# Two row normalisations of a graph network, spaced further apart in the queues of the engines

## The chip, the cores and the metric

The kernel runs as one program on one core of a Trainium2 chip. The metric is the device time of one execution in microseconds (us). Three timed runs of the kernel before gave 3067.92, 3071.25 and 3078.20 us; their median, 3071.25 us, is the number to compare with. The engines are called PE (TensorE, matrix products and transposes), PEld (its weight loads), DVE (VectorE), ACT (ScalarE), POOL (GpSimd, here almost only gathers and scatters) and SP (SyncE, here only the issue of DMAs). Each engine works through its own queue strictly in order, and a waiting instruction holds everything behind it on that engine.

## The reference

Two graph networks run one after the other over 50,000 nodes with 128 features; 12,500 edges join them. Cut to what matters:

```
def cheb(h, W, b):                      # L0
    agg = segment_sum((h * dinv)[src], dst)
    return concat([h, -(agg * dinv)]) @ W + b
h = tanh(cheb(x, W1, b1))
for _ in range(3): h = tanh(cheb(h, W2, b2))
x = layernorm(x + cheb(h, W3, b3))      # rows of 128, eps 1e-5

h = x                                   # L1
for i in range(3):
    e   = edge_attr @ Wl[i] + bl[i]
    agg = segment_sum(relu(h[src] + e), dst)
    h   = leaky_relu((h + agg) @ W[i] + b[i], 0.01)
x = layernorm(x + h)
```

Only nodes that some edge enters get anything from `agg`. For all others the networks are plain dense layers.

## The kernel before, in words

**Dense work and sparse work.** All 50,000 nodes go through the dense layers as if no edge came in, in 49 pairs of blocks of 512 nodes. `dense(k, l, q)` is layer `l` of the first network for block `q` of pair `k`, `gin(k, sub, q)` is a step of the second network: sub 0 turns the rows (PE L1048, copy on ACT L1302), subs 1 to 3 are a product (PE L1058), a bias (ACT L1306) and a leaky ReLU (DVE L1740), sub 4 turns the block back (PE L1053) and adds the input (DVE L1745). Separately, the 12,500 edges, sorted by destination, form 25 blocks of 512 slots that pass through the same layers *with* their messages. These eight sparse phases are called L1 to L4 (hidden), L5 (the fifth layer), and G1, G2, G3 (the second network). A sparse block `b` of G3 is gathered by POOL (`gather`, L924), turned and summed with its edge attributes on PE (L1232, L1234), passed through a ReLU (ACT L1325), scanned along the edges (DVE L1760), multiplied (PE L1058 into `pc`), given bias and leaky ReLU (ACT L1387, DVE L1789), turned back and added to its input (DVE L1812, into the tile `last_rows`). An attribute copy for the next block (ACT L1436, `state_hi`) stands behind it. At the very end POOL scatters the 25 blocks of `last_rows` over the rows of the output (`scatter`, L929), in 100 indirect DMAs, four to a block. Scatter `b` waits until its rows are normalised and until the dense pairs that write the same rows are stored (`pairs_out`, counted up by SP in `out_done`, L804).

**The order of work** is written by a planner. `whole_plan` lays out one list of pieces of work, and each engine issues its part of every piece in the list's order. From pair 35 on two pairs are taken together (`couple_slot`, 20 steps for two pairs, so four streams); the phase G3 is spread over the first 80 of the 140 steps and the last 60 steps (`TAIL_SLOTS`) have no sparse work beside them.

**Norms.** Normalising is done in small pieces that `with_norms` drops between the others. `norm1` and `norm2` belong to the dense pairs, `norm_slots` to the sparse rows of the two phases that end a network, L5 and G3. `norm_slots(ph, m, i)` is step `i` of group `m`. A group is 2 blocks in L5 and 4 blocks in G3, so there are 13 and 7 groups. Step 0 is 8 or 16 `bn_stats` on DVE (L1649), steps 1 to 14 are one or two tiny DVE operations each (mean, variance and a Newton iteration for the inverse root, L1652 to L1659 and L1630 to L1637), each waiting for the one before it, and step 15 makes `s_shift` (L1718). Then `scale_rows(ph, r)` rescales block `r` on ACT with four activations (L1442), and `store_scaled` (L887) stores it, in L5 only; in G3 that piece is empty. `norm2` has the same steps, ends in `d_shift` (L1692) and scales on ACT as well (L1422, `scale_out`).

**Pace.** After each piece of the kinds `dense`, `gin`, `split_x`, `in`, `agg_split`, `state_split`, `new` and `rows` one step of `norm1` and `norm2` is put, and three of `norm_slots`. When the piece `norm_slots` of a block comes up, which it does for every block, all steps of an earlier group that are still waiting are put at once: the flush. The first product of dense layer 1 waits for `w2_in`, the first of layer 2 for the split weights.

Of the kernel before, what the change touches and what calls it, by code (L numbers as in the profile page):

```python
# [37 lines left out]
NORM_STEPS = 4 + 2 + 3 * NEWTON  # L38


L1, L2, L3, L4, L5, G1, G2, G3 = range(8)
# [135 lines left out]
def z_before(k):  # L177


    return k - 1 if k >= FIRST - 1 else k - 2 if k > 1 else None  # L180


def together(k):

    if k < COUPLED:
        return [k]
    k -= (k - COUPLED) % 2
    return [k, k + 1]


def y_before(k):

    if k < EARLY:
        return k - 2 if k > 1 else None
    return k - 4 if k >= EARLY + 4 else max([j for j in range(EARLY) if j % 2 == k % 4], default=None)


def with_norms(plan):


    steps = {"norm1": [], "norm2": [], "norm_slots": []}
    out = []

    def put(what, count):
        out.extend(steps[what][:count])
        del steps[what][:count]

    def pending(what, k):
        return bool(steps[what]) and k is not None and steps[what][0][1] <= k

    def begin(what, at):
        put(what, None)
        if what != "norm_slots":
            k, = at
            pairs = together(k) if what == "norm2" else [k]
            scaled = what == "norm2" and k >= EARLY
            steps[what] = [(what, k, i) for i in range(NORM_STEPS + (1 if scaled else 2))]
            steps[what] += [("scale_out", p, q) for p in pairs for q in range(2)] if scaled else []
            if what == "norm1":
                steps[what].append(("store_y", k))  # L220
            else:
                steps[what] += [("out_done", p) for p in (together(k - 1) if k else [])]
                steps[what] += [("store_out", p) for p in pairs]
            return
        ph, b = at
        if ph not in NORMED or (b + 1) % GROUP[ph] and b + 1 < BLOCKS:
            return
        m = b // GROUP[ph]
        steps[what] = [(what, ph, m, i) for i in range(NORM_STEPS + 1)]
        for r in range(m * GROUP[ph], b + 1):  # L230
            steps[what] += [("scale_rows", ph, r), ("store_scaled", ph, r)]

    for piece in plan:
        what, *at = piece

        if (what == "turn_z" and pending("norm1", z_before(at[0]))) or (what == "load_y" and pending("norm1", at[0])) or (what == "gather" and at[0] == G1):
            put("norm1", None)
        if what == "load_y" and pending("norm2", y_before(at[0])):
            put("norm2", None)
        if what == "gather" and at[0] == G1:  # L240
            put("norm_slots", None)
        if what in steps:
            begin(what, at)
            continue
        out.append(piece)
        if what in ("dense", "gin", "split_x", "in", "agg_split", "state_split", "new", "rows"):
            put("norm1", 1)
            put("norm2", 1)
            put("norm_slots", 3)
    for what in steps:  # L250
        put(what, None)
    return out


def whole_plan():
# [34 lines left out]
    for slot, _ in slots[-TAIL_SLOTS:]:  # L290
        plan += slot
    plan = with_norms(plan) + [("out_done", k) for k in together(last)]

    return plan + [("scatter", b) for b in range(BLOCKS)]
# [16 lines left out]
def gnn_kernel(nc, x, x_turned, src, dst, attr_t, w1, b1, w2, b2, w3, b3, wl, bl, wg, bg, out):  # L311
# [5 lines left out]
    with ctx:  # L317
# [3 lines left out]
        def sem(name):  # L321
            return ctx.enter_context(nc.semaphore(name))
# [7 lines left out]
        def wait(eng, s, count):  # L330
            if count > 0:
                eng.wait_ge(s, count)
# [161 lines left out]
        w1_in, w2_in, weights_in = sem("w1_in"), sem("w2_in"), sem("weights_in")  # L494
# [121 lines left out]
        def dense_blocks(k):  # L616
            if k == PAIRS - 1:
                return [(0, DT, DR), (1, TAIL_T, TAIL_R)]
            return [(0, DT, DR), (1, DT, DR)]
# [19 lines left out]
        def split_layers(k):  # L639
            return SPLIT_FIRST if k < FIRST else SPLIT_LATER  # L640


        def low_count(k, l, q):
            before = len(SPLIT_FIRST) * min(k, FIRST) + len(SPLIT_LATER) * max(k - FIRST, 0)
            return 2 * before + 2 * split_layers(k).index(l) + q + 1
# [383 lines left out]
        def _(pe):  # L1029
# [26 lines left out]
            def product(to, weights, moving, cols, begin=True, end=True):  # L1056
                for i, (w, m) in enumerate(zip(weights, moving)):
                    last = pe.matmul(to[:, 0:cols], w, m, start=begin and i == 0,  # L1058
                                     stop=end and i == len(weights) - 1)
                return last  # L1060
# [4 lines left out]
            def dense(k, l, q):  # L1065
                _, tiles, rows = dense_blocks(k)[q]
                c = tiles * rows
                outs = 2 if l < 4 else 1
                f = lambda i: slice(i * P, (i + 1) * P)
                if (k, l, q) == (0, 1, 0):  # L1070
                    pe.wait_ge(w2_in, 48)
                if (k, l, q) == (0, 2, 0):
                    pe.wait_ge(weights_split, 4)
                    pe.wait_ge(weights_in, 64)
                if l == 0:
                    begun["dense"] = k + 1
                    pe.wait_ge(x_split, 2 * k + q + 1)
                    wait(pe, z_ready, 2 * (k - 1) + q + 1)
                    if begun["gin"] > EARLY:

                        pe.wait_ge(z2_ready, 2 * (begun["gin"] - 1) + q + 1)
                    for i in range(2):
                        if i and k >= FIRST:
                            pe.wait_ge(z_evac, 2 * (k - 1) + q + 1)
                        last = product(mm[q][i], [w1_hi[:, f(i)], w1_lo[:, f(i)], w1_hi[:, f(i)]],
                                       [x_hi[q][:, 0:c], x_hi[q][:, 0:c], x_lo[q][:, 0:c]], c)
                elif l in split_layers(k):
                    w_hi, w_lo = (w2_hi, w2_lo) if l < 4 else (w3_hi, w3_lo)
                    pe.wait_ge(h_ready, 8 * k + 2 * (l - 1) + q + 1)
                    for i in range(outs):  # L1090
                        product(mm[q][i], [w[:, r, f(i)] for r in range(2) for w in (w_hi, w_lo)],
                                [high[q][:, r, 0:c] for r in range(2) for _ in range(2)], c, end=False)
                    pe.wait_ge(h_low, low_count(k, l, q))
                    for i in range(outs):
                        last = product(mm[q][i], [w_hi[:, r, f(i)] for r in range(2)],
                                       [low[q][:, r, 0:c] for r in range(2)], c, begin=False)
                else:
                    w = w2_s if l < 4 else w3_s
                    pe.wait_ge(h_ready, 8 * k + 2 * (l - 1) + q + 1)
                    for i in range(outs):  # L1100
                        last = product(mm[q][i], [w[:, r, f(i)] for r in range(2)],
                                       [h_t[q][:, r, 0:c] for r in range(2)], c)
                last.then_inc(layer_mm if l < 4 else y_mm, 1)
# [111 lines left out]
            def come_in(ph, b):  # L1215
# [34 lines left out]
                turn(pb, scaled[q][:, :, D:2 * D], ST, SR).then_inc(turned, 1)  # L1250

            run(prep=prep, dense=dense, turn_z=turn_z, gin=gin, mm=mm_block, back=back, **{"in": come_in})

        @block.scalar
# [588 lines left out]
```

## Time and profile before

| | kernel before |
|---|---|
| median of three timed runs | 3071.25 us |
| profiled execution, its own time | 3070.99 us |
| its span | 3069.2 us |
| PE / DVE / ACT / POOL busy | 91% / 62% / 65% / 45% |
| phase L5, its row norms | 2181 to 2360 us |
| phase G3, its row norms | 2761 to 2978 us |
| last matmul | near 3034 us |

A profile shows start and duration of each instruction; idle time just before one, and what ended it, stands in brackets. A busy share is an average over a whole run. The last fifth is different from the rest of this kernel: there PE is idle a good part of the time, and its granted clock falls.

### The profile page before, as it was taken

To read this page: it belongs to the slowest core of one execution; us is meant where nothing else is said; L and a number is where in the kernel's file an instruction comes from. 1 tells how busy PE (TensorE), PEld (TensorE's weight loads), DVE (VectorE), ACT (ScalarE), POOL (GpSimd) and SP (SyncE) were. 2 spreads that over 40 slices of the span, in tenths; PEclk is the share of its full clock that TensorE was granted. 3 is DMA by queue.
4 is the path that set the end of the run, shared out by engine and by line. 5 is a ranking of instruction groups with operands and counts; after the bars stand their busy time and mean duration, and the time that the engine had idled before them with its cause. 6 is when DMAs were issued, how large, how long until landed. Compare 5 with 4: busy or idle time off the path is not lost. (4 is left out here: it accounts for less than half of the span.)

```text
span 3069.2 us, 37703 instructions
## 1 busy us (share of the span) xinstructions
PE 2780.1 (91%) x11458; PEld 1843.9 (60%) x11458; DVE 1917.0 (62%) x4968; ACT 1981.7 (65%) x3457; POOL 1366.0 (45%) x1339
## 2 busy tenths in 40 slices
PE   8789999999999999999999998999776998997754
PEld 5556666666666655577767776878443554553322
DVE  4787666666666643366646664665786656676665
ACT  5446666666556577677767776776565886775564
POOL 0006777777770000043424333442553654746476
PEclk9899999999999999999999999999999999997777
DMA  2232222235452165556646664665775886974433
GB/s 70 73 95 58 69 56 63 63 87 169 140 164 75 53 199 196 186 177 210 223 158 207 208 212 151 210 222 178 248 221 155 238 261 200 299 232 132 120 117 105
DMA packets 462535, 483.52 MB, mean 158 GB/s; under 512 B 45565, under 2 KB 378642, under 8 KB 462331
## 3 DMA queue, kind: packets, MB, share of 16 engines
q1 hardware_dynamic: 414332, 388.95, 40.5%
q0 software_dynamic: 48000, 92.14, 10.7%
q8 instruction: 94, 1.54, 0.2%
q14 instruction: 109, 0.88, 0.1%
HBM read 251.34 MB, written 229.80 MB: 157 GB/s over the span
## 5 line engine op out<-in xcount | busy, mean ns | idle before, releaser
L924 POOL DMA_INDIRECT got<-h_tab,h_idx x400 | 412.3, 1031 | 987.1 <-DMA h_tab<-new_rows 518.6
L1289 ACT ACTIVATE h_t<-mm,b_s 128x512 f32<-128x512 f32 x784 | 494.4, 682 | 421.3 <-PE mm L1058 419.9
L1058 PE MATMUL mm<-h_t,w_s 128*128 128x512 f32 x1176 | 531.9, 593 | 0.9 <-ACT h_t L1289 0.9
L1731 DVE TENSOR_TENSOR low<-h_t,high 128x1024 fp32r<-128x1024 f32 x196 | 239.1, 1220 | 365.0 <-ACT high L1293 364.9
L1058 PEld LDWEIGHTS mm<-h_t,w_s 128*128 128x128 f32 x1176 | 216.4, 191 | 224.1 <-issue 219.0
L1058 PE MATMUL mm<-high,w_hi 128*128 128x512 f32 (+1 forms) x784 | 343.6, 438 | 0.0
L1058 PE MATMUL mm<-high,w_lo 128*128 128x512 f32 (+1 forms) x784 | 308.7, 394 | 0.0
L924 POOL DMA_INDIRECT got<-g_tab,g_idx x200 | 213.1, 1066 | 179.5 <-DMA g_tab<-new_rows 71.0
L1740 DVE SCALAR_TENSOR_TENSOR y_t<-y_t 128x512 f32<-128x512 f32 x252 | 173.5, 688 | 160.3 <-ACT y_t L1306 158.6
L1760 DVE TENSOR_TENSOR_SCAN agg<-keep,agg,pa 128x512 f32<-128x512 bf16 x125 | 159.7, 1277 | 137.8 <-PE pb L1048 137.7
L1058 PE MATMUL mm<-low,w_hi 128*128 128x512 f32 (+1 forms) x784 | 212.9, 394 | 11.9 <-DVE low L1731 11.9
L929 POOL DMA_INDIRECT node_tab<-scatter_val,scatter_idx x100 | 104.5, 1045 | 253.9 <-DVE src_idx L1589 223.7
L1340 ACT ACTIVATE scaled<-got,coef 128x256 f32<-128x256 f32 (+1 forms) x500 | 201.9, 484 | 18.9 <-DMA got<-h_tab,h_idx 18.9
L1293 ACT ACTIVATE high<-h_t 128x1024 fp32r<-128x1024 f32 x196 | 207.2, 1057 | 6.2
L1362 ACT ACTIVATE agg_hi<-agg 128x1024 fp32r<-128x1024 f32 x75 | 79.4, 1059 | 168.0 <-DVE agg L1760 168.0
L1058 PEld LDWEIGHTS mm<-high,w_hi 128*128 128x128 f32 x784 | 149.3, 190 | 44.2 <-issue 16.3
L1058 PEld LDWEIGHTS mm<-low,w_hi 128*128 128x128 f32 x784 | 147.9, 190 | 45.6 <-DVE low L1731 14.6
L1058 PEld LDWEIGHTS mm<-high,w_lo 128*128 128x128 f32 x784 | 149.4, 191 | 42.3 <-issue 16.3
L1058 PE MATMUL mm<-y_t,wg_s 128*128 128x512 f32 x264 | 145.6, 651 | 30.3 <-DVE y_t L1740 15.6
L1772 DVE TENSOR_TENSOR state_lo<-state,state_hi 128x1024 fp32r<-128x1024 f32 x75 | 91.8, 1225 | 103.0 <-ACT state_hi L1354 103.0
L1760 DVE TENSOR_TENSOR_SCAN agg<-keep,agg,scaled 128x512 f32<-128x512 bf16 x75 | 96.2, 1282 | 86.6 <-ACT scaled L1325 85.9
L924 POOL DMA_INDIRECT got<-y_tab,y_idx x100 | 105.2, 1052 | 91.4 <-DMA y_tab<-new_rows 36.9
(239 smaller groups left out, 6473.6 us busy)
## 6 DMA issues: line engine op xcount, KB each, us to landing
state_x<-new SPq DMA_DIRECT2D x100, 512.0 KB, 5.0
h_tab<-new_rows SPq DMA_DIRECT2D x100, 512.0 KB, 5.9
state<-state_x SPq DMA_DIRECT2D x100, 512.0 KB, 4.3
g_tab<-new_rows SPq DMA_DIRECT2D x100, 256.0 KB, 4.1
x_t<-in_x_turned SPq DMA_DIRECT2D x97, 256.0 KB, 4.3
y_in<-y_tab SPq DMA_DIRECT2D x69, 256.0 KB, 4.1
out_x<-y_in SPq DMA_DIRECT2D x69, 256.0 KB, 2.6
y_tab<-z_rows SPq DMA_DIRECT2D x65, 256.0 KB, 2.8
```

The source lines that it names most:

```text
L924: pool.indirect_dma_start(out=to, out_offset=None, in_=table, in_offset=bass.IndirectOffsetOnAxis(ap=index, axis=0)).then_inc(done, 16)
L929: pool.indirect_dma_start(out=table, in_=of, in_offset=None, out_offset=bass.IndirectOffsetOnAxis(ap=index, axis=0)).then_inc(done, 16)
L1058: last = pe.matmul(to[:, 0:cols], w, m, start=begin and i == 0, stop=end and i == len(weights) - 1)
L1289: last = act.activation(h_t[q][:, i, 0:c], mm[q][i][:, 0:c], ACT.Tanh, bias=bias[:, i:i + 1])
L1293: last = act.activation(high[q][:, :, 0:c], h_t[q][:, :, 0:c], ACT.Copy)
L1340: last = act.activation(scaled[q][:, j, 0:width], got[q][:, j, 0:width], ACT.Copy, scale=coef[:, t:t + 1])
L1362: act.activation(agg_hi[q][:, :, :], agg[q][:, :, :], ACT.Copy).then_inc(agg_high, 1)
L1731: dve.tensor_tensor(out=low[q][:, :, 0:c], in0=h_t[q][:, :, 0:c], in1=high[q][:, :, 0:c].bitcast(f32), op=ALU.subtract).then_inc(h_low, 1)
L1740: dve.scalar_tensor_tensor(out=tile, in0=tile, scalar=SLOPE, in1=tile, op0=ALU.mult, op1=ALU.max).then_inc(g_ready, 1)
L1760: last = dve.tensor_tensor_scan(agg[q][:, i, :], keep[:, SB * b:SB * (b + 1)], msg[q] if ph in GIN else bank[:, :], agg[1 - q][:, i, SB - ...
L1772: dve.tensor_tensor(out=state_lo[q][:, :, :], in0=state[q][:, :, :], in1=state_hi[q][:, :, :].bitcast(f32), op=ALU.subtract).then_inc(stat ...
```

## The change

The planner's table of pieces does not change; only where the steps of `norm_slots` fall in it does. In G3 there is now one step after each piece instead of three, and no flush at all: a new group's steps are appended behind what is still waiting. In L5 there are two steps after each piece, and the flush comes only when a new group begins, no longer at each block. (The test `G3 in steps["norm_slots"][0]` looks for the number 7 anywhere in the tuple, so a few steps of L5 whose group, step or block number is 7 are put singly too.) Besides, PE's wait for all split weights stands one dense layer earlier, in place of the wait for `w2_in`.

```diff
     def begin(what, at):
-        put(what, None)
         if what != "norm_slots":
+            put(what, None)
             k, = at
...
         m = b // GROUP[ph]
-        steps[what] = [(what, ph, m, i) for i in range(NORM_STEPS + 1)]
+
+        if ph != G3:
+            put(what, None)
+        steps[what] += [(what, ph, m, i) for i in range(NORM_STEPS + 1)]
         for r in range(m * GROUP[ph], b + 1):
             steps[what] += [("scale_rows", ph, r), ("store_scaled", ph, r)]
...
             put("norm2", 1)
-            put("norm_slots", 3)
+            put("norm_slots", 1 if steps["norm_slots"] and G3 in steps["norm_slots"][0] else 2)
...
                 if (k, l, q) == (0, 1, 0):
-                    pe.wait_ge(w2_in, 48)
-                if (k, l, q) == (0, 2, 0):
                     pe.wait_ge(weights_split, 4)
                     pe.wait_ge(weights_in, 64)
```

Counted in pieces that carry steps, a group of G3 needed 5 of them before its rows could be rescaled and needs 15 now, and its four rescalings, which stood together, stand two pieces apart. A group has 24 steps and its successor comes after some 22 such pieces, so the groups fall slightly behind: the step 0 of groups 0 to 6 stands at pieces 1887, 1911, 1935, 1959, 1983, 2007 and 2031 of the program, where before it was 1887, 1909, 1930, 1952, 1974, 1993 and 1996. The sparse blocks end at piece 1996 in both, so groups 5 and 6 and all rescaling from block 16 on now lie in the tail.

The queue of ACT around the first group's rescaling in G3, before and after (`new` and `state_hi`, `scaled` are sparse, `y_t`, `z_t` dense). Line numbers of the changed kernel are higher by one.

```order
L1387 ACTIVATE new<-pc,bg_s 128x512
L1436 ACTIVATE state_hi<-new 9x512
L1442 ACTIVATE last_rows<-last_rows,s_shift,d_rstd 128x128 x16
L1306 ACTIVATE y_t<-mm,bg_s 128x512
L1325 ACTIVATE scaled<-pa 128x512
```

```order
L1388 ACTIVATE new<-pc,bg_s 128x512
L1437 ACTIVATE state_hi<-new 9x512
L1443 ACTIVATE last_rows<-last_rows,s_shift,d_rstd 128x128 x4
L1326 ACTIVATE scaled<-pa 128x512
L1443 ACTIVATE last_rows<-last_rows,s_shift,d_rstd 128x128 x4
L1388 ACTIVATE new<-pc,bg_s 128x512
L1437 ACTIVATE state_hi<-new 9x512
L1303 ACTIVATE y_t<-mm 128x512
L1443 ACTIVATE last_rows<-last_rows,s_shift,d_rstd 128x128 x4
L1303 ACTIVATE y_t<-mm 128x512
L1443 ACTIVATE last_rows<-last_rows,s_shift,d_rstd 128x128 x4
```

The sixteen activations in a row have become four times four, with sparse and dense work between them.

The queue of DVE behind the `bn_stats` of the second group in G3, before and after, where `norm2` of a dense couple is under way too (its steps and those of `norm_slots` read alike; `agg` is the scan, `new` the leaky ReLU of a sparse block).

```order
L1649 BN_STATS d_stats<-last_rows 128x6 x16
L1652 TENSOR_TENSOR d_a<-d_stats 128x16
L1653 SCALAR_TENSOR_TENSOR d_b<-d_stats 128x16
L1656 SCALAR_TENSOR_TENSOR d_mean<-d_a,d_stats 128x16
L1657 SCALAR_TENSOR_TENSOR d_var<-d_a 128x16
L1760 SCALAR_TENSOR_TENSOR agg<-keep,agg,scaled 128x512
L1656 SCALAR_TENSOR_TENSOR d_mean<-d_a,d_stats 128x16
L1657 SCALAR_TENSOR_TENSOR d_var<-d_a 128x16
L1659 SCALAR_TENSOR_TENSOR d_var<-d_b,d_var 128x16
L1630 TENSOR_SCALAR d_a<-d_var 128x16
L1632 TENSOR_SCALAR d_rstd<-d_a 128x16
L1789 SCALAR_TENSOR_TENSOR new<-new 128x512
```

```order
L1650 BN_STATS d_stats<-last_rows 128x6 x16
L1631 TENSOR_SCALAR d_a<-d_var 128x16
L1653 TENSOR_TENSOR d_a<-d_stats 128x16
L1654 SCALAR_TENSOR_TENSOR d_b<-d_stats 128x16
L1813 TENSOR_TENSOR last_rows<-pd,res 128x512
L1633 TENSOR_SCALAR d_rstd<-d_a 128x16
L1657 SCALAR_TENSOR_TENSOR d_mean<-d_a,d_stats 128x16
L1658 SCALAR_TENSOR_TENSOR d_var<-d_a 128x16
L1635 SCALAR_TENSOR_TENSOR d_a<-d_rstd 128x16
L1660 SCALAR_TENSOR_TENSOR d_var<-d_b,d_var 128x16
L1761 SCALAR_TENSOR_TENSOR agg<-keep,agg,scaled 128x512
```

Between two large operations there is now one step of each norm.

The queue of DVE in the last dense couple, before and after (`128x4` are steps of the last sparse group, `128x16` of the dense norm).

```order
L1740 SCALAR_TENSOR_TENSOR y_t<-y_t 128x512
L1637 SCALAR_TENSOR_TENSOR d_rstd<-d_b,d_rstd 128x16
L1740 SCALAR_TENSOR_TENSOR z_t<-z_t 128x512
L1634 SCALAR_TENSOR_TENSOR d_a<-d_rstd 128x16
L1740 SCALAR_TENSOR_TENSOR z_t<-z_t 128x336
```

```order
L1741 SCALAR_TENSOR_TENSOR y_t<-y_t 128x512
L1638 SCALAR_TENSOR_TENSOR d_rstd<-d_b,d_rstd 128x16
L1638 SCALAR_TENSOR_TENSOR d_rstd<-d_b,d_rstd 128x4
L1741 SCALAR_TENSOR_TENSOR z_t<-z_t 128x512
L1635 SCALAR_TENSOR_TENSOR d_a<-d_rstd 128x16
L1719 SCALAR_TENSOR_TENSOR s_shift<-d_mean,d_rstd 128x4
L1741 SCALAR_TENSOR_TENSOR z_t<-z_t 128x336
```

The steps of the last sparse group, which stood ahead of this stretch, have moved into it.

## Rows read from the trace of the kernel before

**Rows 1.** Page, granted clock of PE in 40 slices of the span, tenths.
```profile
PEclk9899999999999999999999999999999999997777
```

**Rows 2.** Timeline of POOL at the end: start, duration, work, [idle before <-releaser].
```profile
2908.78 1.44 POOL L924 DMA_INDIRECT got<-g_tab,g_idx  x1 [11.84 <-PE pa L1234]
...
2914.33 1.45 POOL L929 DMA_INDIRECT out_x<-last_rows,scatter_idx  x1 [0.16 <-issue]
...
3049.54 0.18 POOL L1020 TENSOR_TENSOR carrier<-carrier 1x1 f32<-1x1 f32 x1 [9.28 <-SPq L804]
...
3058.74 0.96 POOL L929 DMA_INDIRECT out_x<-last_rows,scatter_idx  x1 [0.31 <-issue]
```

**Rows 3.** Waits, 2730 to 2910 us: who for whom, us, times, longest.
```profile
PEld pa L1232 <- ACT state_hi L1436: 46.3, 17, 7.4
...
ACT last_rows L1442 <- DVE s_shift L1718: 24.2, 4, 8.7
```

**Rows 4.** Tile `s_shift`: who waited for it (us, times).
```profile
ACT last_rows L1442: 41.0, 7
ACT new_rows L1442: 36.2, 12
```

**Rows 5.** Tile `d_shift` from 2735 us on: idle until it came (us, times).
```profile
DVE d_shift L1692: 10.5, 7
```

**Rows 6.** Timeline of ACT in G3.
```profile
2825.80 6.26 ACT L1442 ACTIVATE last_rows<-last_rows,s_shift,d_rstd 128x128 f32<-128x128 f32 x16 [8.74 <-DVE s_shift L1718]
...
2964.09 6.26 ACT L1442 ACTIVATE last_rows<-last_rows,s_shift,d_rstd 128x128 f32<-128x128 f32 x16 [9.63 <-DVE s_shift L1718]
...
2976.25 1.65 ACT L1442 ACTIVATE last_rows<-last_rows,s_shift,d_rstd 128x128 f32<-128x128 f32 x4 [0.91 <-DVE s_shift L1718]
```

**Rows 7.** Timeline of DVE in the same stretch.
```profile
2816.76 3.19 DVE L1649 BATCH_NORM_STATS2 d_stats<-last_rows 128x6 f32<-128x128 f32 x16
...
2825.38 0.17 DVE L1637 SCALAR_TENSOR_TENSOR d_rstd<-d_b,d_rstd 128x16 f32<-128x16 f32 x1
2825.59 0.18 DVE L1718 SCALAR_TENSOR_TENSOR s_shift<-d_mean,d_rstd 128x16 f32<-128x16 f32 x1
...
2835.61 0.17 DVE L1634 SCALAR_TENSOR_TENSOR d_a<-d_rstd 128x16 f32<-128x16 f32 x1
2835.69 0.69 DVE L1740 SCALAR_TENSOR_TENSOR y_t<-y_t 128x512 f32<-128x512 f32 x1
```

**Rows 8.** Timeline of PE in the same stretch.
```profile
2823.08 2.07 PE L1058 MATMUL pc<-state,wg_s 128*128 128x512 f32 x2 [4.50 <-DVE new L1789]
...
2834.72 0.79 PE L1232 MATMUL pa<-state_hi,state_lo 9*128 9x512 f32 x1 [6.10 <-ACT state_hi L1436]
...
2838.05 1.92 PE L1058 MATMUL pc<-state,wg_s 128*128 128x512 f32 x2
...
2842.70 1.02 PE L1058 MATMUL mm<-y_t,wg_s 128*128 128x512 f32 x2
```

**Rows 9.** Windows: us, busy us of PE, PEld, DVE, ACT, POOL, granted clock, DMA, GB/s.
```profile
2782.00:2958.00 176.00, 125.40 (x404) 65.98 (x402) 113.08 (x340) 97.09 (x205) 103.20 (x106) 0.77 0.43 126
2181.00:2350.00 169.00, 133.72 (x524) 75.91 (x524) 136.31 (x442) 100.47 (x233) 77.10 (x81) 0.97 0.72 218
...
2960.00:2970.00 10.00, 1.09 (x4) 0.71 (x4) 8.09 (x41) 5.91 (x16) 7.86 (x10) 0.54 0.13 52
```

**Rows 10.** Timeline of DVE in the tail, during dense products.
```profile
3003.66 0.69 DVE L1740 SCALAR_TENSOR_TENSOR y_t<-y_t 128x512 f32<-128x512 f32 x1
...
3004.27 0.17 DVE L1636 TENSOR_TENSOR d_b<-d_a,d_var 128x16 f32<-128x16 f32 x1
...
3004.52 0.69 DVE L1740 SCALAR_TENSOR_TENSOR y_t<-y_t 128x512 f32<-128x512 f32 x1
```

**Rows 11.** Timeline of the start: last split of weights, first product of layer 1.
```profile
11.09 0.42 DVE L1466 TENSOR_TENSOR w_lo<-w_s,w_hi 128x256 fp32r<-128x256 f32 x1
...
13.49 7.11 PE L1058 MATMUL mm<-h_t,w_s 128*128 128x512 f32 x16 [0.89 <-ACT h_t L1289]
```

## The prediction, written before the changed kernel was run

> **What bounds the kernel now.** I read the page first: up to about 2700 us PE is nearly always busy, and the change hardly touches that part. In the last four slices the granted clock is at 0.7 to 0.8 of full speed [rows 1], which says that there PE waits. So the second view was the end. POOL issues its last gather block from 2908.78 us, starts to scatter at 2914.33, scatters 23 blocks without a pause, then waits 9.28 us for SP's count of stored dense pairs, and scatters the last two blocks; the last scatter is issued at 3058.74, and the span ends 9.5 us after its 0.96 us are over [rows 2]. Two things therefore set the end. First the dense work (its last stores), which is late by 9.28 us. Just behind it the scatter chain: without that wait POOL would end 9.28 us sooner and not more, unless its last gather came sooner too, and that gather was held by the sparse pipeline of G3 (11.84 us behind PE's `pa` product). Whatever shortens G3 moves both.
>
> Third view, the waits of G3. PE waits longest for the attribute copy on ACT: 46.3 us in 17 waits, up to 7.4; ACT waits 24.2 us in 4 pieces for `s_shift` [rows 3]. Over all groups of G3 the wait for `s_shift` is 41.0 us in 7, in L5 36.2 us in 12 [rows 4]. The dense norm, which has the same sixteen steps but gets one per piece, made ACT wait only 10.5 us in 7 in the same stretch, 1.5 us each [rows 5].
>
> Fourth view, one group from close by. DVE takes 3.19 us for 16 `bn_stats` from 2816.76 and pushes all steps through by 2825.59 (`s_shift`) [rows 7]. ACT had nothing else allowed to it for 8.74 us and then spent 6.26 us on sixteen rescalings, until 2832 [rows 6]. PE got its `new` operand 4.50 us late and its attribute copy 6.10 us late, 10.6 us in all, and came back at the lower of its two clock levels: two product records take 1.92 us at 2838.05, and 1.02 us at 2842.70, when the clock was back [rows 8]. From 2782 to 2958 us PE is busy 125.4 of 176 us at a mean clock of 0.77, DVE 113 and ACT 97: nothing is full, so the phase is bound by turns of waiting. In L5 PE is busy 133.7 of 169 at 0.97 and DVE 136.3 [rows 9].
>
> **The change part by part.** No instruction is added or removed except waits; all durations stay.
>
> *G3, groups 0 to 4 (before the tail).* With one step per piece the wait for `s_shift` should look like the dense norm's, 1.5 us instead of 41.0/7 = 5.9. The sixteen rescalings become four bursts of 1.65 us (the size of the last, four-fold row [rows 6]) with the attribute copy and the ReLU between them, so PE's 6.10 becomes about 1.6. The 3.19 us of `bn_stats` stay one burst, so of the 4.50 about 3 stay. That saves 10.6 - 4.6 = 6.0 us for the group of 2825 us. Of about five products done at the half clock I count two as recovered, (1.92 - 1.02) each, 1.8 us. That is 7.8 us for a group whose ACT wait was 8.74. Groups 0 to 4 waited 41.0 - 9.63 - 0.91 = 30.5 us, 6.1 each, so 7.8 x 6.1/8.74 = 5.4 each, 27 us for five. The bursts of the dense norm stay and something else will be late next: PE's dense products behind DVE's two interleaved norms, and the next sparse ReLU. I keep three quarters, **20 us**. Ends: none of it (0), or the whole 27 plus the clock below.
>
> A tiny step costs DVE 0.21 us when it follows the step it depends on (2825.38 to 2825.59), but 0.08 when it stands before an independent operation (2835.61 to 2835.69) [rows 7]. So separating 15 steps frees up to 15 x 0.13 = 2.0 us of DVE per group, which is within the 5.4, not on top. The Trainium skill (VectorE: DVE Perf Modes, section "The DRAIN you can't avoid") says that eight copies with a semaphore after each take as long as eight with one at the end, so it would have no such saving; those rows, 0.21 against 0.08, disagree. By that rule the backlog of DVE would stay 2 us a group longer and 5 x 2.0 x 3/4 = 7 us of the 20 would go, which would put the sum near 3051.
>
> *The tail.* Before, groups 5 and 6 are flushed at 2954 to 2978 us: PE is busy 1.09 of the 10 us from 2960 [rows 9], and ACT waits 9.63 + 0.91 us and spends 6.26 + 1.65 us [rows 6], 18.5 us. Now blocks 16 to 24 are rescaled between dense products. Products come every 0.86 us there (3003.66 to 3004.52), with one tiny step hidden in the 0.86 [rows 10]. A burst of 1.65 and two biases of 0.69 are 3.0 us against 1.72 for two products, so it costs up to 1.3, and nine of them 12 us. The second tiny step (0.08 by rows 7) fits beside 0.61 + 0.25 only because the 0.25 is mostly waiting for ACT: I count nothing, and 0.2 us for each of some 40 if it doesn't fit, 8 us. The two bursts of `bn_stats` are the old ones. Net 18.5 - 12 = 6; as some of it only moves, **2 us** gained. Ends: 6 gained, 10 lost.
>
> *L5.* Twelve waits of 3.0 us would become 1.5 each, 18 us of ACT. But DVE is the busy engine there (136 of 169), PE's clock is whole, and the last two groups are still flushed together where G1 begins. I take a third, **6 us**. Ends: 0 and 18, as for ACT alone. SP's 25 stores of normalised rows move back a few places with the rescaling; the loads behind them are two blocks ahead, and the normed tiles are asked for again only two groups later, so nothing.
>
> *The scatter.* The 92 scatters before the wait fill 2914.33 to 3040.26, 1.37 us each [rows 2], so block 20 is scattered some 110 us after 2914.33, and is rescaled at piece 2023, 31 pieces before the end of the dense work, near 3000 us. So 24 us of cover; block 24 (piece 2047, near 3030) has about the same. Nothing.
>
> *The start.* The last weight split ends at 11.51 us, and the product that now waits for it began at 13.49, for `h_t` [rows 11]. Covered by 2.0 us: nothing.
>
> Sum: 20 + 2 + 6 = 28 us. Against the profiled execution's own 3070.99 us (0.3 below the median, span plus 1.8) this gives **3043 us**. Both ends move: the last gather by 26 (G3's first four groups and L5 mostly), and the scatter chain has 9.28 us in hand.
>
> **The rivals.**
> A, *the waits only change names*: DVE's sixteen `bn_stats` and the dense norm's own rescaling already hold each couple, and with one step per piece the two norms overlap always instead of now and then. For it: nine pieces in ten now carry a step. Against it: the 8.74 us in which ACT had nothing to do. Gain 0 to 9, about 3067.
> B, *the scatter takes over*: the tail and the dense work gain, but the last gather doesn't move, because the sparse chain (gather, turn, ReLU, scan, product) is a chain of latencies of its own. Then only 9.28 us can be had: 3062. For it: the gather waited for `pa`. Against it: `pa` itself waited for ACT.
> C, *the tail pays*: slower. All 60 pieces of the tail are dense and each adds a step to DVE, and nine rescaling bursts sit between biases that four streams wait for. Price: 9 x 1.3 + 40 x 0.25 + 2 x 3.19 = 28 us against the 18.5 of the old flush: 10 us worse, 3081, if G3 gains nothing; it decides as soon as G3 and L5 together gain under 10 us.
> D, *the clock comes back as a whole*: PE's 125.4 busy us at 0.77 would be 97 at full clock, 28 us less on an engine that others wait for. With half of that on the path beyond the forecast: 3029; with all, 3015. For it: the clock falls just in the stalls (0.54 at 2960 [rows 9]). Against it: each couple's own stalls remain. The Trainium skill (TensorE: Matmul & The Clock Gate, Part 1) has the throttled state as the default that activity releases, and the two lengths, 1.92 and 1.02, agree; by it alone, with every stall gone, the sum would be D's.
> That the change doesn't do what it says I exclude; the order of instructions shows it.
>
> **How the numbers follow.** Forecast (gain 15 to 37): 0.50. D: 0.10. B (gain 9 to 15): 0.14. A: 0.14. C: 0.12. A measurement of this kernel tells 0.3% from no change, 9.2 us. Faster is forecast, D and most of B: 0.72. Same is A and a little of B and C: 0.16. Slower is most of C: 0.12. The range takes D's half and reaches to A and the mild end of C: 3018 to 3075.
>
> **What would show it.** Right: ACT's wait for `s_shift` in G3 falls from 41 to about 10 us, the rescalings appear as x4 with other work between; PE's wait for `state_hi` falls by half; the last gather comes 20 to 30 us sooner; the clock from 2782 on is above 0.8; POOL still waits some us for SP near the end. Wrong: if ACT's wait is gone but the last gather comes at the same time (B or A); if dense couples in the tail take longer than before (C); if L5 begins and ends its norms as far apart as before, my 6 us were nothing.

## The result and the profile after

| | before | changed |
|---|---|---|
| median | 3071.34 us (4 runs) | 3025.77 us (3023.82 to 3027.45, 4 runs) |
| ratio | | 0.9849, 95% interval 0.9831 to 0.9867 |
| span of the profiled execution | 3069.2 us | 3023.9 us |

The changed kernel is 45.6 us faster, with the same work. (The median of before is now that of four runs; the prediction had three of them, with 3071.25 us.) This is the row of the granted clock from the page of the changed kernel. Its last four slices read 9, 8, 8 and 7, where [rows 1] has four times 7:

```profile
PEclk9899999999999999999999999999999899999887
```

Where the 45 us come from is best read from the first and the last execution of one line. The row add closes each sparse block of L5 (`new_rows`) and G3 (`last_rows`). Of the kernel before, by tile; behind the colon stand the shortest, median and longest duration in ns, then the first and the last start in us:

```profile
L1812 DVE TENSOR_TENSOR new_rows<-pd,res x25: 666/692/692, 2181.1 to 2348.5; 128x512 f32<-128x512 f32 x25
...
L1812 DVE TENSOR_TENSOR last_rows<-pd,res x25: 674/684/693, 2760.7 to 2961.4; 128x512 f32<-128x512 f32 x25
```

Of the changed kernel (its line numbers are one to three higher):

```profile
L1813 DVE TENSOR_TENSOR new_rows<-pd,res x25: 662/690/693, 2181.0 to 2342.1; 128x512 f32<-128x512 f32 x25
...
L1813 DVE TENSOR_TENSOR last_rows<-pd,res x25: 676/683/691, 2757.2 to 2911.3; 128x512 f32<-128x512 f32 x25
```

From its first row add to its last, L5 took 167.4 us and takes 161.1; 3.5 us of that are left when G3 begins (2760.7 against 2757.2). G3 took 200.7 us and takes 154.1, which is 46.6 less. From the last row add to the end of the span it was 107.8 us and is 112.6, which is 4.8 more. 3.5 + 46.6 - 4.8 = 45.3, the difference of the spans. These lengths repeat well from one execution to the next: G3 takes 200.7 us again in the profile of a kernel that differs from before in one wait only (below, PE's weight wait), and 154.3 us in a second profile of the changed kernel. The times at which the phases start differ more; L5's first row add lies between 2178 and 2189 us in the profiles of this document.

The windows of G3 and of the tail in the kernel before (columns as in [rows 9]: the stretch, its length, busy time of PE, PEld, DVE, ACT and POOL, granted clock, DMA share, GB/s):

```profile
2761.00:2961.00 200.00, 141.63 (x456) 74.06 (x455) 129.25 (x381) 112.73 (x237) 121.83 (x125) 0.79 0.45 130
2961.00:3049.00 88.00, 47.51 (x154) 26.45 (x154) 57.27 (x213) 61.81 (x131) 63.36 (x73) 0.75 0.34 110
```

and in the changed one:

```profile
2757.00:2911.00 154.00, 125.47 (x452) 66.39 (x451) 119.62 (x355) 106.78 (x221) 115.53 (x111) 0.90 0.57 164
2911.00:3004.00 93.00, 50.01 (x164) 26.33 (x162) 58.30 (x240) 66.77 (x147) 73.56 (x87) 0.80 0.35 112
```

In G3 PE executes the same matmuls (456 and 452 records) in 125.5 instead of 141.6 busy us, at a granted clock of 0.90 instead of 0.79, and it is idle 28.5 us instead of 58.4. Busy time times clock is 112 and 113 us, so the clock accounts for the whole difference in busy time. So of the 46 us some 30 are stalls and 16 are the clock.

Who waited in those stretches. Before (us, times, longest; each from the list of waits of its stretch, as in [rows 3]):

```profile
POOL got L924 <- PE pa L1234: 47.0, 9, 11.8
PE pa L1232 <- ACT state_hi L1436: 41.8, 10, 7.2
ACT last_rows L1442 <- DVE s_shift L1718: 30.4, 5, 8.7
...
PE pc L1058 <- DVE new L1789: 11.8, 3, 5.4
```

Changed:

```profile
PE pa L1233 <- ACT state_hi L1437: 23.7, 9, 6.8
...
POOL got L927 <- PE pa L1235: 9.0, 5, 3.5
...
ACT last_rows L1443 <- DVE s_shift L1719: 3.7, 3, 1.8
PE pc L1061 <- DVE new L1790: 2.4, 2, 1.3
```

PE's two waits, for the attribute copy of ACT and for the `new` of DVE, fall from 53.6 to 26.1 us, which is nearly the whole of its recovered idle time. ACT's wait for `s_shift` in the whole phase is 7.4 us in 6, against 41.0 in 7 [rows 4]. One group from close by, ACT of the changed kernel (start, duration, what, [idle before]):

```profile
2855.85 1.65 ACT L1443 ACTIVATE last_rows<-last_rows,s_shift,d_rstd 128x128 f32<-128x128 f32 x4 [1.53 <-DVE s_shift L1719]
2857.40 0.57 ACT L1303 ACTIVATE y_t<-mm 128x512 f32<-128x512 f32 x1
2857.88 0.58 ACT L1326 ACTIVATE scaled<-pa 128x512 f32<-128x512 f32 x1
2858.36 1.64 ACT L1443 ACTIVATE last_rows<-last_rows,s_shift,d_rstd 128x128 f32<-128x128 f32 x4
```

Where ACT stood idle for 8.74 us and then spent 6.26 in one row [rows 6], it waits 1.53 us, and the ReLU (`scaled`) and a dense copy pass between the first two of four rescalings.

The end on POOL:

```profile
2872.31 0.94 POOL L927 DMA_INDIRECT got<-g_tab,g_idx  x1 [2.13 <-PE pa L1235]
...
3004.28 0.18 POOL L1023 TENSOR_TENSOR carrier<-carrier 1x1 f32<-1x1 f32 x1 [0.85 <-SPq L807]
...
3013.48 0.96 POOL L932 DMA_INDIRECT out_x<-last_rows,scatter_idx  x1 [0.31 <-issue]
```

Against [rows 2], the gather block that started at 2908.78 starts at 2872.31, 36.5 us sooner, and POOL's wait for SP in front of block 23 shrinks from 9.28 to 0.85 us. These two make 44.9 of the 45.3 us: the scatter chain used up nearly all that it had in hand, and dense stores and scatters now end together.

### The profile page after: what moved, and what is told of

Its sections match the earlier page's. It is cut to its first block and busy times, and to the rows that moved or that the text cites. A ratio compares the mean times of both kernels' runs of the same rounds, so it can differ in the third digit from the quotient of the medians.

```text
span 3023.9 us, 37702 instructions
## 1 busy us (share of the span) xinstructions
PE 2767.8 (92%) x11458; PEld 1833.8 (61%) x11458; DVE 1905.5 (63%) x4968; ACT 1983.2 (66%) x3457; POOL 1371.3 (45%) x1339
```

## The experiments

All times are compared with runs of the kernel before on the same chip, in three sets. In the first set (G3 alone, L5 alone, the two halves) it had a median of 3076.83 us, in the second (no empty pieces, seven early scatters, both, statistics by block) 3076.28, in the third (the others) 3075.13. The expectations of the first set give absolute times, which were worked out from 3071 us; they are read here as gains over that.

### The phases apart

G3 alone (L5 as before; PE's weight wait moved as in the change):

```diff
+        if what != "norm_slots" or at[0] != G3:
+            put(what, None)
         if what != "norm_slots":
-            put(what, None)
...
-            put("norm_slots", 1 if steps["norm_slots"] and G3 in steps["norm_slots"][0] else 2)
+            put("norm_slots", 1 if steps["norm_slots"] and steps["norm_slots"][0][1] == G3 else 3)
```

> Only the last phase is changed (single steps, no flush, as in the changed kernel); the fifth layer keeps three steps after a piece and the flush at each block. Theory G (nearly all of the 45 us comes from G3's stalls): 3025 to 3032 us, ACT's wait for s_shift about 8 us in G3 and 36 us in L5, and the first row add of G3 near 2761 us as in before. Rival L (the fifth layer carries a good part, since an earlier end of L5 also shifts gathers and dense pairs against each other): over 3036 us.

Measured: 3035.39 us, 41.4 under before, ratio 0.9865 (0.9849 to 0.9882). As a gain this is G's (39 to 46 us). G3 takes 154.3 us from first to last row add, as in the changed kernel, and ACT waits 7.1 us for `s_shift` in G3 and 35.0 in L5, where G said 8 and 36.

L5 alone is the counterpart, two steps and the flush at a group's beginning in L5, three steps and the flush at each block in G3. (It has not the few single steps that the test for the number 7 gives L5 in the changed kernel.)

> Only the fifth layer is changed (two steps, flush at a group's beginning alone); G3 keeps its three steps and its flush at each block. Theory G: 3064 to 3070 us, the last row add of L5 some 6 us sooner, half of that lost again before G3. Rival L: under 3060 us. Rival N (the fifth layer gives nothing): 3071 us.

Measured: 3065.52 us, 11.3 under before, ratio 0.9955 (0.9940 to 0.9970). Its row adds:

```profile
L1814 DVE TENSOR_TENSOR last_rows<-pd,res x25: 676/685/692, 2755.7 to 2956.3; 128x512 f32<-128x512 f32 x25
L1814 DVE TENSOR_TENSOR new_rows<-pd,res x25: 667/692/692, 2182.2 to 2341.2; 128x512 f32<-128x512 f32 x25
```

L5 takes 159.0 us, 8.4 less than before, and G3 200.6, as before. So by the lengths of the phases the two edits do not touch each other. By the times, 41.4 + 11.3 = 52.7 us is 3 to 7 more than the 45.6 and 49.2 us of both together, which is within the intervals. The gain, 11 us (9 to 18 by the interval), lies above G's 1 to 7 us and at the edge of L's.

PE's weight wait alone:

```diff
                 if (k, l, q) == (0, 1, 0):
-                    pe.wait_ge(w2_in, 48)
-                if (k, l, q) == (0, 2, 0):
                     pe.wait_ge(weights_split, 4)
```

> Only PE's wait for the split weights stands one dense layer earlier; the order of all other work is that of before. The weights were split 2.0 us before the product that now waits for them: within 0.1% of before, the first product of layer 1 at 13.5 us. Rival: the two waits at one instruction cost one more wait instruction of PE, under 0.1 us.

Measured: 3075.19 us against 3075.13, ratio 1.0002 (0.9992 to 1.0011); the first product of layer 1 starts at 13.48 us, against 13.49 [rows 11]. The weight wait is worth nothing.

### The two halves of G3's edit

Both halves are cut from the kernel with G3 alone; the diffs are against that one. The steps of DVE apart, the sixteen rescalings in a row (G3 only, no flush):

```diff
-            put("norm_slots", 1 if steps["norm_slots"] and steps["norm_slots"][0][1] == G3 else 3)
+            head = steps["norm_slots"][0] if steps["norm_slots"] else ("", L5)
+            put("norm_slots", 3 if head[1] != G3 else 1 if head[0] == "norm_slots" else 8)
```

> As the first of these, but the rescalings of a group in G3 stand together again: DVE's sixteen steps go singly over fifteen pieces, then all sixteen activations of ACT stand in one row. Theory S (the loss was ACT standing idle behind the steps of DVE, 41 us in 7 waits): ACT's wait for s_shift falls to about 10 us and most of the gain stays, 3030 to 3040 us. Rival R (the loss was the 6.3 us row of activations itself, six times): most of the gain goes, 3050 to 3065 us.

Measured: 3049.40 us, 27.4 under before, ratio 0.9913 (0.9897 to 0.9930). Its row adds in G3:

```profile
L1815 DVE TENSOR_TENSOR last_rows<-pd,res x25: 677/685/692, 2765.3 to 2940.4; 128x512 f32<-128x512 f32 x25
```

and its waits in that stretch:

```profile
PE pa L1235 <- ACT state_hi L1439: 33.6, 7, 10.9
...
ACT last_rows L1445 <- DVE s_shift L1721: 5.6, 4, 2.3
PE pc L1063 <- DVE new L1792: 3.9, 2, 2.4
```

The reverse, DVE's steps in threes as before and the rescalings apart (G3 only, no flush):

```diff
-            put("norm_slots", 1 if steps["norm_slots"] and steps["norm_slots"][0][1] == G3 else 3)
+            head = steps["norm_slots"][0] if steps["norm_slots"] else ("", L5)
+            put("norm_slots", 3 if head[1] != G3 or head[0] == "norm_slots" and head[3] < 15 else 1)
```

> The other half: in G3 the sixteen steps of DVE go three to a piece as before, with no flush, and the four rescalings stand apart, one in two pieces. Theory S: ACT waits 20 to 35 us for s_shift again, at the first rescaling of a group, and 3045 to 3060 us. Rival R: 3025 to 3038 us, since ACT has no long row any more.

Measured: 3049.47 us, 27.4 under before, ratio 0.9904 (0.9882 to 0.9927). Its row adds in G3:

```profile
L1815 DVE TENSOR_TENSOR last_rows<-pd,res x25: 675/684/693, 2771.0 to 2945.9; 128x512 f32<-128x512 f32 x25
```

and its waits in that stretch:

```profile
ACT last_rows L1445 <- DVE s_shift L1721: 26.5, 5, 7.5
...
PE pa L1235 <- ACT state_hi L1439: 23.1, 10, 4.7
...
PE pc L1063 <- DVE new L1792: 15.0, 4, 5.4
```

(The four runs of this kernel lie in two pairs, 3043 to 3044 and 3055 to 3056 us, and the profile is of the slowest. The kernel before it ran from 3047 to 3052. So the equal medians say less than the lengths of G3.)

Neither theory S nor R is right alone: each half shortens G3 by the same amount, 200.7 to 175.1 and to 174.9 us, 25.6 and 25.8, and together they make 46.6. The waits say by which way. Spacing DVE's steps takes away PE's wait for `new` (11.8 to 3.9) and ACT's for `s_shift`; PE's wait for the attribute copy stays at 33.6, with one of 10.9, since the row of rescalings is still there. Spacing the rescalings shortens the second (41.8 to 23.1), and leaves the first (15.0) and ACT's idle time (26.5).

Neither half has the flush. In the order of the kernel before it is the flush that puts a group's four rescalings, sixteen activations, at one place, so taking it out belongs to the second half. No run takes out the flush and nothing else.

The changed kernel with two steps after a piece in G3 as well:

```diff
-            put("norm_slots", 1 if steps["norm_slots"] and G3 in steps["norm_slots"][0] else 2)
+            put("norm_slots", 2)
```

> The changed kernel with two steps after a piece in G3 too, still without a flush. Theory H (half the loss lay in DVE's steps in a row, half in the row of rescalings, as the two half changes say): rescalings in rows of four, one to a piece, are still apart, and the backlog of DVE is between the two: 35 to 43 us under before, ACT's wait for s_shift in G3 15 to 25 us. Rival F (only the flush mattered): 45 us or more under before.

Measured: 3041.88 us, 33.3 under before, ratio 0.9890 (0.9873 to 0.9906), 15.9 slower than the changed kernel in the same set. The flush is gone here, so rival F falls. H expected 35 to 43 us, a little more than was measured, and its mechanism fails: ACT waits only 8.8 us for `s_shift` in the whole phase. What is back is PE's wait for `new`. In the stretch of G3:

```profile
PE pc L1061 <- DVE new L1790: 15.8, 4, 4.8
...
ACT last_rows L1443 <- DVE s_shift L1719: 3.1, 4, 1.2
```

So ACT's wait for `s_shift`, from which the prediction had scaled its term, is not the measure of what the pacing costs: here it is small and G3 still takes 178.5 us, 24.4 more than in the changed kernel. Two things differ from it at once: DVE's steps stand in twos, and the rescalings one piece apart instead of two. The kernel without empty pieces (below) has the second alone, and G3 takes 164.9 us in it; that leaves 13.6 us for the steps in twos, about as much as PE's wait for `new` has grown (2.4 to 15.8).

### What sets the end now

The changed kernel once more, for the third set:

> The changed kernel once more, as the one to compare the next three with on the same chip: 0.983 to 0.987 of before, some 42 to 50 us under it.

Measured: 3025.97 us, 49.2 under before, ratio 0.9841 (0.9827 to 0.9854).

Without the empty store pieces of G3, so that a group has 20 pieces and the groups no longer fall behind:

```diff
-            steps[what] += [("scale_rows", ph, r), ("store_scaled", ph, r)]
+            steps[what] += [("scale_rows", ph, r)] + ([("store_scaled", ph, r)] if ph == L5 else [])
```

> The changed kernel without the empty store pieces of G3: a group has 20 pieces instead of 24, so the groups no longer fall behind, rescalings stand one piece apart, and in the tail 11 fewer pieces carry a step (four rescalings of block 16 to 19 return to G3). Compared with the changed kernel, which was 45.6 us under before. Theory T (the 4.8 us that the dense tail is longer come from the work moved into it, and scatters have under 1 us in hand less): dense stores 3 to 5 us sooner, but the scatter chain then sets the end, so the time is 45 to 49 us under before. Rival: packing the four rescalings closer brings the 6 us row back, G3 5 us longer: 38 to 44 us under before.

Measured: 3029.39 us, 46.9 under before, ratio 0.9843 (0.9826 to 0.9861): no different from the changed kernel. G3 takes 164.9 us here, 10.8 more, so rival and theory both have a part. From the last row add to the end it is 106.0 us instead of 112.6, which gives 6.6 of the 10.8 back, and POOL does not wait at block 23. PE's wait for the attribute copy in G3 is as long as with all sixteen rescalings in one row (33.6):

```profile
PE pa L1233 <- ACT state_hi L1437: 33.5, 7, 10.8
```

The empty store pieces, which do no work, had put the rescalings two pieces apart instead of one. With two steps to a piece the same wait was 24.5 us, although the rescalings stood one piece apart there too. So the distance alone does not decide, and what else does is left open.

The same, with four `bn_stats` behind each row add in place of sixteen at a group's end (in the table of pieces, `stats_slots`; the last block's stay in the queue of steps):

```diff
+        if ph == G3:
+            (steps[what] if b == BLOCKS - 1 else out).append(("stats_slots", ph, b))
...
-        steps[what] += [(what, ph, m, i) for i in range(NORM_STEPS + 1)]
+        steps[what] += [(what, ph, m, i) for i in range(1 if ph == G3 else 0, NORM_STEPS + 1)]
```

> As the first of these, and the 16 bn_stats of a group in G3 are taken block by block, four behind each row add (0.8 us each) instead of 3.2 us in one row. The prediction kept 3 us of each group's stall for that row. If it was right G3's sparse part shortens by 1 to 3 us a group, 5 to 15 us, and the last gather comes as much sooner: 52 to 62 us under before. If the row was hidden: 45 to 49 us.

Measured: 3027.31 us, 49.0 under before, ratio 0.9840 (0.9823 to 0.9857). The row of 3.2 us cost nothing that can be measured, at the end or in G3, which takes as long here as without this edit. These are the row adds of the kernel without empty pieces, then of this one:

```profile
L1813 DVE TENSOR_TENSOR last_rows<-pd,res x25: 673/684/692, 2757.0 to 2921.9; 128x512 f32<-128x512 f32 x25
L1827 DVE TENSOR_TENSOR last_rows<-pd,res x25: 675/683/692, 2749.6 to 2914.2; 128x512 f32<-128x512 f32 x25
```

That is 164.9 and 164.6 us, where 5 to 15 less were expected if the prediction's 3 us a group were right. The timeline shows who is last (the last dense rescaling on ACT, its store on SP, then POOL):

```profile
2991.54 2.79 ACT L1425 ACTIVATE y_in<-y_in,d_shift,d_rstd 128x128 f32<-128x128 f32 x7
...
2993.20 1.50 SPq L802 DMA_DIRECT2D out_x<-y_in  x2
...
3004.31 0.18 POOL L1025 TENSOR_TENSOR carrier<-carrier 1x1 f32<-1x1 f32 x1
```

The last dense store is issued by 2994.7, and POOL comes to block 23 only at 3004.31, without any wait. In this kernel the scatter chain alone sets the end, and about 9 us of dense time are lost behind it.

So the chain was attacked. Seven scatters between the last gathers of the changed kernel (blocks 0 to 6 ahead of the gathers of blocks 14 to 24):

```diff
+    for piece in plan:
+        if piece[:2] == ("gather", G3) and piece[2] in EARLY_SCATTERS:
+            for b in range(done, EARLY_SCATTERS[piece[2]]):
+                out.append(("scatter", b))
+            done = EARLY_SCATTERS[piece[2]]
+        out.append(piece)
...
+EARLY_SCATTERS = {14: 1, 16: 2, 18: 3, 20: 4, 21: 5, 23: 6, 24: 7}
```

> The changed kernel with the scatters of blocks 0 to 6 put between the last gathers of G3 on POOL, where POOL waits anyhow; all else as changed. Theory T: POOL waited only 0.85 us for the dense stores at its end, so dense work and scatters end together, and taking 7 x 5.5 us off the scatter chain lets POOL wait some 35 us in front of block 23, with the time unchanged: 43 to 47 us under before. Rival U (the scatter chain is the bound now, or the dense stores are slowed by it): 50 us or more under before. Rival V (gathers delayed by the scatters hold the sparse blocks): under 38 us below before.

Measured: 3039.51 us, 36.8 under before, ratio 0.9886 (0.9866 to 0.9907), slower than the changed kernel; rival V. The four runs spread from 3031.45 to 3044.75 us, and the profile is of the fastest.

```profile
2896.01 0.97 POOL L935 DMA_INDIRECT got<-g_tab,g_idx  x1 [0.31 <-issue]
...
3011.01 0.18 POOL L1031 TENSOR_TENSOR carrier<-carrier 1x1 f32<-1x1 f32 x1 [23.04 <-SPq L815]
```

POOL is no longer last: it waits 23.04 us for the dense stores. But the first gather of the last block comes at 2896 instead of 2872 us, and G3 takes 166.9 us, 12.8 more. Counted from G3's first row add, the dense stores are ready 12.9 us later than in the changed kernel.

Both edits together (no empty pieces, seven early scatters):

> Both edits of the two kernels before together. Theory T: neither alone can give much, together the dense tail becomes the only end: 48 to 52 us under before. If T is wrong about who comes last, this one is no better than the better of the two.

Measured: 3032.27 us, 44.0 under before, ratio 0.9848 (0.9826 to 0.9870): no better than the first alone. T's sum failed; POOL waits 14.4 us for SP, and G3 is at 174.4 us.

At last the kernel with the statistics by block, and only three early scatters, ahead of the gathers of blocks 20, 22 and 24:

> The kernel with bn_stats block by block, and three scatters (blocks 0 to 2) put in front of the gathers of G3's blocks 20, 22 and 24. In that kernel POOL never waited for SP at block 23, and the last dense rescaling began 9.7 us ahead of where it did in the changed kernel: theory P says that there the scatter chain alone set the end, by up to 9 us. Then three scatters of 5.5 us out of the chain, put where POOL waited 15.7 us for PE, give 4 to 9 us more: 53 to 58 us under before, and POOL waits for SP again. Rival: the gathers come as much later as before with seven early scatters (the last one some 24 us late) and the sparse blocks with them: no gain over that kernel, 45 to 50 us under before.

Measured: 3029.47 us, 45.7 under before, ratio 0.9842 (0.9824 to 0.9860): no gain, and the time is the rival's. The last gather block comes 21.7 us later than with the statistics by block alone:

```profile
2891.36 0.97 POOL L937 DMA_INDIRECT got<-g_tab,g_idx  x1 [0.30 <-issue]
...
3008.37 0.18 POOL L1033 TENSOR_TENSOR carrier<-carrier 1x1 f32<-1x1 f32 x1
```

Of these 21.7 us, 8.5 are only a later start of G3, and L5 had started 10.9 us later already, where the edit changes nothing. Counted from G3's first row add the gather comes 13.2 us later, against some 16.5 us that three scatters take, and G3 is not longer (163.5 us). The chain on POOL, from that add to block 23, is 4.4 us shorter. A gain of that size is not shown by the times and not excluded by them.

The early scatters found little idle time on POOL. In the changed kernel POOL waited only 9.0 us for `pa` in all of G3, where it had waited 47.0 before; seven scatters took it down to 0.6 and pushed the gathers back by the rest of their time, and three took the 15.7 us of the kernel with statistics by block down to 10.0. So no version was found that beats the changed kernel; the four others within its interval differ from it by less than can be told.

## Why the prediction came out as it did

The time, 3025.8 us, lies in the range of 3018 to 3075, and the direction was right. But the forecast case was a gain of 15 to 37 us and 3043 us, and the gain was 45.6; that is rival D's ground, which had one chance in ten. The range reached down to 3018 only for D's sake, so that the time lies in it is no merit of the sum, which was short by 17.3 us.

- *What bounds the kernel* was right: dense stores late by 9.28 us, the scatter chain just behind, both moved by G3. The last gather moved by 36.5 us, where the prediction said 26. (The 46.3 us of [rows 3] are the wait of PE's weight loads; PE's own wait for the attribute copy was 38.1 us in that stretch.)
- *G3's 20 us was the term that was mis-sized*: 46.6 us were measured, or 42.3 if one ends the phase where the prediction did, ahead of the last flush (the row adds at 2955.2 and 2909.3). By its own working (6.0 us of stalls and 1.8 of clock in 7.8) the 20 us were some 15 of stalls and 5 of clock; measured were 30 and 16. Three of its steps made it too small. First, "I keep three quarters": nothing became late in place of the old stalls; PE's waits for ACT and DVE fell by 27.5 us, and none of its other waits grew by more than 0.4 us. Second, the clock: two of five products a group were counted as recovered, which is 6 us over five groups after the scaling and 5 after the discount, and it was 16 us of PE's busy time. Third, the scaling by ACT's wait for `s_shift`: the experiment with two steps has that wait nearly as small as the changed kernel and is 15.9 us slower. The group that was worked out, 2825 us, had the right two waits, `new` and the attribute copy; seen from here, adding those two up over the phase (53.6 us in the list of waits) would have been the better base. PE's idle time in the window was in sight too, 50.6 of 176 us in [rows 9].
- *The 3 us that the row of `bn_stats` was to keep* per group were not there: PE waits 2.4 us for `new` in all of the changed kernel's G3, and with the row split by block G3 takes 164.6 us against 164.9.
- *The saving at DVE's tiny steps* (0.21 us behind the step that it depends on, 0.08 before an independent operation [rows 7]) fits what came: DVE's busy time over the whole kernel fell from 1917.0 to 1905.5 us with the same 4968 instructions. The rule on semaphores in the Trainium skill (VectorE: DVE Perf Modes, "The DRAIN you can't avoid"), as the prediction applied it, would have had no such saving. How much of the end hung on it was not measured.
- *The tail* was to gain 2 and cost 4.8, counted from the last row add, within the ends given (6 gained, 10 lost). But part of the old flush lay ahead of that add in DVE's queue (ACT's wait of 9.63 us began at 2954.5). Counted from the row add before it, ahead of the flush, the tail cost 0.6 us. So it was a miss by some 3 us and no gain. ACT's busy time in the tail rose from 61.8 to 66.8 us, as blocks 16 to 19 moved in.
- *L5's 6 us*: the phase is 6.3 us shorter in the pair of profiles and 8.4 with L5 alone, and in the times L5 alone was worth 11.3 us, 9 to 18 by its interval. ACT's wait for `s_shift` in L5 fell from 36.2 to 26.1 us, not by the 18 that were taken as the whole, so a third of it was the wrong base and about the right size.
- *The scatter's cover* of 24 us for blocks 20 and 24 held: no scatter waited for rescaled rows. The weight wait cost nothing, as said.
- *Rival B* half came true: the scatter chain used 8.4 of its 9.28 us in hand, and would have been the bound, had the last gather not moved. *Rival C* had its place (the tail) with the right sign, at 0.6 to 4.8 of its 10 us; it was far from deciding. *Rival D* asked for half of 28 us of clock on top of the forecast; 16 us came in all, 11 more than the forecast held. Of the 26.6 us by which G3's term was short these 11 are the smaller part, and stalls the larger. So D had nearly the right time, and its reason covers less than half. *Rival A* failed: the waits did not only change names.
- *The signs*: the clock (0.90), the wait for the attribute copy (41.8 to 23.7 us) and ACT's 7.4 us came as said. POOL's wait near the end was to stay "some us" and was 0.85.

## What to carry to other kernels

When PE idles in a phase where no engine is full, add up PE's own waits by releaser over the phase, and look at what stands in the queue ahead of each releaser: a row of small operations that nobody is waiting for can cost its whole length each time. Here the sixteen rescalings and the sixteen steps of DVE did cost the phase time, and the row of `bn_stats`, 3.2 us, did not. Space such work one step per piece, on both engines that carry it: here each half of the spacing alone shortened the phase by the same 26 us, and two steps in place of one lost 16 us of the gain. Don't discount a removed stall without naming what takes its place, and price the clock that comes back with it from busy time at both levels. When the end of one execution moves by some us, compare the lengths of phases, which repeated within 0.2 us in G3 here, before the times.

## What the runs showed of the hardware

In G3 the same matmuls took 141.6 busy us at a granted clock of 0.79 and 125.5 at 0.90, and busy time times clock stayed the same (112 and 113 us). The clock was low where PE stood idle (0.54 in the window of [rows 9] with PE busy 1.09 of 10 us), so a third of the phase's gain came without any wait of its own. The Trainium skill (TensorE: Matmul & The Clock Gate, Part 1) calls the lower level the default that activity releases, and both windows agree. An indirect DMA mostly occupies POOL for 1.25 to 1.3 us from start to start, whether it gathers or scatters, and single ones for up to 2.3 us (in the changed kernel, the gathers at 2873.56 and 2875.83). POOL's queue holds 200 of them for G3 (100 gathers, 100 scatters). Once its waits were gone, none of the three other orders that were run gave a faster kernel.
